# A recommendation tower on one core: the scratch of the grams laid out with the quarters next to the samples

## The diff under test

The scratch in DRAM is laid out as feature, column, quarter, sample instead of quarter, feature, column, sample. The 256 samples of a pair are then 1 KB in one piece, and a chunk is one read instead of four. The tile of grams grows from 27 to 40 columns; ScalarE fills the last 13 by a second copy from the same bank. The writes of a group are four, one for each quarter, of 32 partitions x 40 columns x 64 samples, in pieces of 256 bytes that lie 1 KB apart in DRAM. The counts of the semaphores follow.

```diff
--- before.py
+++ after.py
@@ -76,7 +76,7 @@
         rows = [sbuf(f"rows{b}", [P, len(GATHERED), D]) for b in range(2)]
         extra = sbuf("extra", [P, TILES, D])
         index = sbuf("index", [P, groups * TILES, COLUMNS], int32)
-        grams = sbuf("grams", [P, FEATURES, IN_QUAD])
+        grams = sbuf("grams", [P, WIDTH, IN_QUAD])
         pairs = sbuf("pairs", [P, 2, CHUNKS, N])
         hidden1 = sbuf("hidden1", [P, L1, N])
         hidden2 = sbuf("hidden2", [P, L2, N])
@@ -96,7 +96,7 @@
         w1_dense_second = hidden2[:].rearrange("p a b -> p (a b)")
         by_sample = [turned[b][:, 0:N * FEATURES].rearrange("d (n f) -> d n f", f=FEATURES) for b in range(2)]
 
-        scratch = nc.dram_tensor("scratch", (QUADS, ROW, WIDTH, IN_QUAD), fp32).ap()
+        scratch = nc.dram_tensor("scratch", (ROW, WIDTH, QUADS, IN_QUAD), fp32).ap()
 
         look_ps = [psum(f"look_ps{b}", [P, 2, N]) for b in range(2)]
         mid_ps = [psum(f"mid_ps{b}", [P, BANK]) for b in range(3)]
@@ -141,8 +141,8 @@
         y_copied = sem("y_copied")
         y_stored = [sem(f"y_stored{b}") for b in range(2)]
 
-        SCRATCH_DMAS = 2 * 16
-        PAIRS_DMAS = CHUNKS * QUADS * 16
+        SCRATCH_DMAS = QUADS * 16
+        PAIRS_DMAS = CHUNKS * 16
         WEIGHT_DMAS = 5 * 16
 
         def after(eng, sem, count):
@@ -209,11 +209,9 @@
         block = ctx.enter_context(nc.Block())
 
         def load_pairs(eng, g, c, signal):
-            for s in range(QUADS):
-                first = s * ROW * WIDTH + c * CHUNK_I * (WIDTH + 1) + 1
-                skewed = bass.AP(scratch.tensor, first * IN_QUAD,
-                                 [[(WIDTH + 1) * IN_QUAD, CHUNK_I], [IN_QUAD, SHIFTS], [1, IN_QUAD]])
-                eng.dma_start(pairs[0:CHUNK_ROWS, g % 2, c, s * IN_QUAD:(s + 1) * IN_QUAD], skewed).then_inc(signal, 16)
+            first = c * CHUNK_I * (WIDTH + 1) + 1
+            skewed = bass.AP(scratch.tensor, first * N, [[(WIDTH + 1) * N, CHUNK_I], [N, SHIFTS], [1, N]])
+            eng.dma_start(pairs[0:CHUNK_ROWS, g % 2, c, :], skewed).then_inc(signal, 16)
 
         @block.sync
         def _(sp):
@@ -237,9 +235,8 @@
                 sp.wait_ge(mid_out, gram_number(g, STEPS - 1) + 1)
 
                 after(sp, pairs_in, PAIRS_DMAS * g)
-                flat = scratch.rearrange("s i j x -> (s i) j x")
-                sp.dma_start(flat[:, 0:FEATURES], grams[:]).then_inc(scratch_in, 16)
-                sp.dma_start(flat[:, FEATURES:WIDTH], grams[:, 0:SHIFTS]).then_inc(scratch_in, 16)
+                for s in range(QUADS):
+                    sp.dma_start(scratch[:, :, s], grams[s * ROW:(s + 1) * ROW]).then_inc(scratch_in, 16)
                 sp.wait_ge(scratch_in, SCRATCH_DMAS * (g + 1))
 
                 after(sp, layer1_done, 2 * (g - 1))
@@ -398,9 +395,9 @@
                 if o == 0 and g + 1 < groups:
                     pe.wait_ge(pairs_in, PAIRS_DMAS * (g + 1))
                 if o == 0 and g + 1 == groups:
-                    pe.wait_ge(pairs_in, PAIRS_DMAS * (g + 1) - 2 * QUADS * 16)
-                    pe.wait_ge(middle_chunk_in, QUADS * 16)
-                    pe.wait_ge(last_chunk_in, QUADS * 16)
+                    pe.wait_ge(pairs_in, PAIRS_DMAS * (g + 1) - 2 * 16)
+                    pe.wait_ge(middle_chunk_in, 16)
+                    pe.wait_ge(last_chunk_in, 16)
                 if o == 2:
 
                     after(pe, y_copied, g)
@@ -586,9 +583,11 @@
                 if k == 0:
 
                     after(act, scratch_in, SCRATCH_DMAS * g)
-                nc.scalar.copy(grams[:, :, k * IN_STEP:(k + 1) * IN_STEP],
-                               mid_ps[gram_number(g, k) % 3][:, 0:IN_STEP * FEATURES].rearrange(
-                                   "p (x j) -> p j x", j=FEATURES)).then_inc(mid_out, 1)
+                of_step = mid_ps[gram_number(g, k) % 3][:, 0:IN_STEP * FEATURES].rearrange(
+                    "p (x j) -> p j x", j=FEATURES)
+                nc.scalar.copy(grams[:, 0:FEATURES, k * IN_STEP:(k + 1) * IN_STEP], of_step)
+                nc.scalar.copy(grams[:, FEATURES:WIDTH, k * IN_STEP:(k + 1) * IN_STEP],
+                               of_step[:, 0:SHIFTS]).then_inc(mid_out, 1)
 
             def relu1(g, half):
                 act.wait_ge(layer1_done, 2 * g + half + 1)
```

## The computation

```
e = stack([tbl_k[ids[:, k]] for k in range(26)], axis=1)              # (2048, 26, 128), fp32
combined = concatenate([dense[:, None, :], e], axis=1)                # (2048, 27, 128)
interactions = einsum('bnd,bmd->bnm', combined, combined)             # 27 x 27 of each sample
z = concatenate([dense, interactions[:, triu(27, k=1)]], axis=1)      # 128 + 351 columns
h = maximum(concatenate([z, dense], axis=1) @ W_top1 + b_top1, 0)     # 607 -> 512
h = maximum(h @ W_top2 + b_top2, 0)                                   # 512 -> 256
y = h @ W_top3                                                        # 256 -> 1
```

## Baseline

| | |
|---|---|
| time, median of 3 runs | 383.88 us (383.86 to 384.89) |
| the profiled execution: its own time / its span | 384.17 / 382.2 us |
| busy: TensorE matmul, weight load | 335.4 us (88%), 301.5 us (79%) |
| busy: VectorE, ScalarE, GpSimd | 184.2, 124.8, 259.7 us |
| granted TensorE clock, mean | 0.973 |
| the chain that ended last, by engine | PE 56%, POOL 28%, issue 10%, DMA 3%, DVE 2%, ACT 1% |
| DMA, all queues | 31,460 packets, 44.86 MB, 17,843 of them under 512 B |

### Profiler output for the unedited kernel

The page is one execution under the profiler, slowest core; times in us unless marked ns, Lnnn a source line. Parts: engine busy times, 40 slices in busy tenths (PEclk is TensorE's granted clock), DMA queues, the critical chain, the costliest instruction groups (busy, mean ns, idle before and its releaser), DMA issues.

```text
span 382.2 us, 13200 instructions
## 1 busy us (share of the span) xinstructions
PE 335.4 (88%) x6088; PEld 301.5 (79%) x6088; DVE 184.2 (48%) x90; ACT 124.8 (33%) x215; POOL 259.7 (68%) x275
## 2 busy tenths in 40 slices
PE   0788867686799899999799999999999999999995
PEld 0778757676788789889788898889888898888774
DVE  3899990337442297227532497227824396200000
ACT  2343441242223341334233341324222343324211
POOL 4877877777777777777777777777777777760200
PEclk9999995799899999999899999999999999999999
DMA  7766536944422445126421445125432533250400
GB/s 203 174 166 175 147 80 163 283 153 121 117 73 57 156 114 138 51 58 203 132 73 50 157 122 130 57 57 196 109 101 56 190 82 82 92 175 22 161 17 0
DMA packets 31460, 44.86 MB, mean 117 GB/s; under 512 B 17843, under 2 KB 23219, under 8 KB 31406
## 3 DMA queue, kind: packets, MB, share of 16 engines
q1 hardware_dynamic: 22038, 26.32, 22.9%
q0 software_dynamic: 8576, 17.44, 17.2%
q10 hardware_dynamic: 792, 0.26, 0.4%
HBM read 33.50 MB, written 10.49 MB: 115 GB/s over the span
## 4 chain that ended last, share of the span: by engine, by line
PE 56%; POOL 28%; issue 10%; DMA 3%; DVE 2%; ACT 1%; ACTq 0%; DVEq 0%
POOL rows L324 27%; PE look_ps L354 20%; PE mid_ps L392 10%; PE layer_ps L410 10%; PE layer_ps L419 7%; PE mid_ps L366 5%; PE layer_ps L407 3%; DVE match L523 2%; POOL extra L335 2%; DMA rows<-in_table,index 1%; DMA index<-in_index 1%; PE layer_ps L427 1%; ACT hidden L602 0%; ACT hidden L596 0%; ACTq L216 0%
## 5 line engine op out<-in xcount | busy, mean ns | idle before, releaser
L324 POOL DMA_INDIRECT rows<-in_table,index x256 | 248.2, 970 | 81.8 <-issue 75.0
L523 DVE TENSOR_TENSOR match<-look_ids,row_number_ps 125x2048 fp32r<-125x2048 int16 x76 | 172.6, 2286 | 141.5 <-PE look_ps L354 135.4
L354 PE MATMUL look_ps<-match,table_high 125*128 125x256 f32 x608 | 159.9, 299 | 19.3 <-DVE table_low L531 17.5
L354 PE MATMUL look_ps<-match,table_low 125*128 125x256 f32 x608 | 153.7, 289 | 0.0
L354 PEld LDWEIGHTS look_ps<-match,table_high 125*128 125x128 f32 x608 | 120.7, 198 | 24.0 <-issue 14.3
L354 PEld LDWEIGHTS look_ps<-match,table_low 125*128 125x128 f32 x608 | 120.8, 199 | 0.2 <-issue 0.2
L392 PEld LDWEIGHTS mid_ps<-turned 128*32 128x32 f32 x4096 | 46.3, 111 | 18.1 <-issue 14.5
L392 PE MATMUL mid_ps<-turned 128*32 128x27 f32 x4096 | 55.5, 197 | 4.9 <-ACT turned L580 1.5
L366 PE MATMUL mid_ps<-identity,rows 128*128 128x128 f32 x256 | 42.1, 289 | 16.6 <-DMA rows<-in_table,index 14.0
L565 ACT COPY turned<-look_ps 128x512 f32<-128x512 f32 (+1 forms) x40 | 31.8, 795 | 71.7 <-PE look_ps L354 71.7
L576 ACT COPY turned<-mid_ps 128x512 f32<-128x512 f32 x64 | 42.7, 673 | 26.2 <-PE mid_ps L366 25.8
(11 more groups left out here) (25 smaller groups left out, 52.1 us busy)
## 6 DMA issues: line engine op xcount, KB each, us to landing
scratch<-grams SPq DMA_DIRECT2D x8, 864.0 KB, 3.8
look_ids<-in_look_rows SPq DMA_DIRECT2D x40, 128.0 KB
rows<-in_table,index POOLq DMA_INDIRECT x256
scratch<-grams SPq DMA_DIRECT2D x8, 416.0 KB, 5.1
pairs<-scratch SPq DMA_DIRECT2D x88, 29.2 KB
grams<-in_table SPq DMA_DIRECT2D x4, 448.0 KB
pairs<-in_table SPq DMA_DIRECT2D x3, 448.0 KB
hidden<-in_table SPq DMA_DIRECT2D x3, 448.0 KB
```

What stands on the lines that cost most here:

```text
L324: pool.indirect_dma_start(out=rows[j % 2][:, at, :], out_offset=None, in_=tables[GATHERED[at]], in_offset=bass.IndirectOffsetOnAxis(ap=ind ...
L354: last = nc.tensor.matmul(look_ps[pair % 2][:, r % 2, :], part[0:table_rows, r, c, :], match[number % 2][0:table_rows, c, :], start=(c == ...
L523: nc.vector.tensor_tensor(match[number % 2][0:table_rows], look_ids[b][0:table_rows, r % 2].unsqueeze(1).broadcast_to(shape), row_number_p ...
```

## Forecast, written ahead of the run

TensorE was taken to set the pace; the terms on the path summed to close to zero, plus 0.7 us for late ScalarE copies and gathers sharing DMA engines, giving 384.6 us, 8 times in 10 between 383.3 and 387.9.

## Timing with the edit

The edit cost 1.2% of the run time.

| | before | changed |
|---|---|---|
| time, median | 383.88 us (383.86 to 384.89) | 388.47 us (388.10 to 389.74) |
| ratio to before, 95% interval | | 1.0119 (1.0090 to 1.0148) |
| span of the profiled execution | 382.2 us | 386.4 us |

A forecast was written before the change was run, and what follows sets the result against it.

The forecast's parts named there:

- the writes' term: Last group's scratch: 5,120 pieces of 256 bytes at about 235 GB/s, so 1.31 MB takes 5.6 us instead of 3.6.
- The reads behind the scratch: Last group: three reads, 0.75 us of issue and some 2.5 us to land, in near 365.
- the 1.7 us that the prediction had in hand before layer 1: Last group: the reads are in near 365, still before layer 1 starts at 366.70.
- Only the last group is near the end of the chain: Elsewhere one group's scratch travels while TensorE, nearly always busy after the first groups, works on others.
- the sum: Terms on the path: close to zero, plus 0.7 us for late copies on ScalarE and gathers sharing the DMA engines.
- The price of the second copy: Ahead of the reads, a second copy of 208 columns, about 0.33 us.
- The nine removed reads are off the path: Nine of twelve reads a group go; no gain, since even now the reads are in before layer 1 starts.
- The way to the other side: 256-byte writes cost twice such reads: 11.2 us, last scratch in near 367.3, layer 1 held until 370.3; 387.4 us; slower 0.42.

## Looking back

### Why the prediction was wrong

The forecast was 384.6 us, with 383.3 to 387.9 and no more than 0.42 for slower by over 0.3%; the kernel took 388.47 us against 383.88, ratio 1.0119. The main cause: the scratch of a group is in 10 to 11 us after its first write is issued, where it took 5.1 to 5.3, and in the last two groups TensorE runs out of other work meanwhile. In the profiled execution this cost 2.15 us ahead of the last group's grams and 2.0 us ahead of its layer 1, and 1.7 us more because TensorE ran that layer's first 3 us at 1.2 GHz after its wait. With long pieces and the old reads put back for the last two groups alone, the ratio fell from 1.0119 to 1.0049.

- **The size of the writes' term was wrong.** The prediction priced 256-byte writes like 256-byte reads, 235 GB/s at full share, which put the scratch of the last group in 7.3 us after its first write. The changed kernel wrote at 153 GB/s with the DMA engines 0.62 to 0.65 busy, and the scratch was in after 10.0 us. Two things add up. Short pieces: with the writes still from 128 partitions but in 256-byte pieces, they ran at 209 to 227 GB/s instead of about 390 to 430, and the scratch was in after 7.5 us instead of 4.8. And 32 partitions at a time: with four quarter writes of 10 KB pieces it was in after 7.2 us. The reads' rate was near the first; the prediction didn't price the second at all. The Trainium skill, "SBUF — State Buffer", section "Door 1: The DMA port swizzle", says that a range of 32 partitions reaches 8 of the 16 ports and a range of 128 all of them; by estimate that halves the rate, and the runs go the same way, 7.2 against 4.8 us from the first write to the first read. "DMA: Bandwidth & Descriptors" of the Trainium skill, section "Specifications", puts line rate at pieces of 512 bytes and more; 209 to 227 GB/s against 394 and 429 agrees.
- **The reads behind the scratch were priced too low as well.** Three reads with 0.75 us of issue and some 2.5 us to land make 3.3 us; from SyncE's read to the start of layer 1, which waited for the reads, it took 4.5 us (364.73 to 369.20). The writes' 2.7 us and these 1.2 us used up the 1.7 us that the prediction had in hand before layer 1 and left some 2.0.
- **"Only the last group is near the end of the chain" was wrong.** ScalarE may not overwrite the grams until the scratch of the group before is in. In the steady groups there are 18 us or more between its last copy of one group and its first of the next; between the last two, 9.6 in the kernel before. The changed kernel's ScalarE stood idle 4.93 us there, until the scratch was in (2.84 us in the kernel before, where the scratch had long been in), and TensorE 2.41. The kernel's text showed this wait and the prediction didn't ask how late it may come.
- **The clock was not in the sum.** After idling 1.38 and 1.51 us TensorE was granted 0.50 for some 3 us, and six matmuls took 2.77 us instead of 1.46. Where this happens varies: the changed kernel's clock stayed at 1.00 after the longer wait of 2.41 us one group earlier, while in three other runs it fell just there, after waits of 1.94, 1.98 and 2.66 us, and not at the end. Each of these falls cost 1.6 to 1.7 us. The run that wrote short pieces from 128 partitions waited 2.21 us without one.
- **The price of the second copy was right in size:** 0.33 us forecast, 0.34 measured, and the kernel with this copy alone took 383.67 us beside 383.37, ratio 1.0019 (0.9996 to 1.0042).
- **"The nine removed reads are off the path" held for the kernel before, but they may be worth something in the changed one.** With a late scratch and all twelve reads, the first gram step of a group grew from about 1.9 to 3 to 4 us, and the kernels took 390.0 us (quarter writes of long pieces) and 391.3 us (short pieces from 128 partitions), no less than the changed one. Three reads are out of the way before that step. This is read from traces; no run changed the number of reads alone.
- **The way to the other side that the prediction named, a scratch late in the last group, was the right kind;** that its 387.4 us lie near the measured time is luck. It had the scratch in 13.8 us after the last gram copy, where 10.8 were measured, and left out the wait one group earlier and the clock.

What the last groups cost can be seen from the first gram copy of the group before the last to the end: 62.5 us before, 62.8 with the copy alone, 65.4 with short pieces, 66.3 with quarter writes, 68.7 with both, each of one profiled execution; 1.6 to 1.7 us in each of the last two are such a fall of the clock. With long pieces put back for the last two groups alone the kernel took 385.5 us, ratio 1.0049 (1.0016 to 1.0082), and its first six groups were no later than before. What stays open is how much each of the two waits costs by itself: with long pieces in the last group alone it took 386.3 us, within the spread of the other. Open too is what makes the clock fall after one wait and not after another, and what the long reads would give with writes from all 128 partitions, which no run tried.

### What to carry to other kernels

Price a store by where its rows stand as well as by its pieces: a write from a quarter of the partitions and a write in 256-byte pieces each cut the rate to a little over half here, and the layout that makes reads long can pay for it twice. A transfer that overlaps in the steady state is on the path in the last rounds, so follow every wait on its semaphore there, those that free a buffer too. Merging reads may be worth more than the reads' own time if it moves them out of the way of the next step; no run here isolated that.

### What the runs showed of the hardware

- How long a write held SyncE's queue did not follow the number of its pieces. Behind nothing, a write of 3,456 pieces of 256 bytes held it 0.36 to 0.39 us, and one of 128 long pieces 0.32 to 0.33; the write issued right after it, of 1,664 pieces of 256 bytes, held it 3.4 to 4.1 us. The changed kernel's writes of 1,280 short pieces took 0.6 to 3.8 us, median 1.4.
- Writes from two queues that came from different quarters ran at 201 to 229 GB/s with the DMA engines 0.96 to 0.99 busy, one quarter at a time at 153 GB/s and 0.62. The Trainium skill, "DMA: Bandwidth & Descriptors", section "Issuing engines are not separate DMA queues", says that several issuing engines save only the time of the issue; the run with two queues differs from this, as its rate rose by 31 to 50%. The run that moved short pieces from 128 partitions through one queue at 227 GB/s shows that such a rate needs no second queue.
- A gram step of 128 small matmuls took 3 to 4 us beside 256-byte reads with a DMA share of 0.37, and 1.85 us in the changed kernel at a share of 0.66 to 0.71; two other steps of the changed kernel took 2.8 us at shares of 0.84 and 0.30. It was not the share of the DMA engines as such.
- TensorE's granted clock fell to 0.50, which is 1.2 GHz, for some 3 us in the last two groups of four runs, after idle times of 1.38 and 1.51 (one soon after the other), 1.94, 1.98 and 2.66 us; it stayed at 1.00 after 2.21 and 2.41 us in two.
